# Dummy products of TensorE round the first maximum rows of a gated cross-attention and mixture-of-experts block

## What was changed

Five dummy products are put between the context products and the transposition of the first maximum rows, and the dummy products behind the transposition become four instead of three.

```diff
             context(1)
+            spin(sring[1], 5)
             max_rows(0)
-            spin(sring[1], 3)
+            spin(sring[1], 4)
             pe.wait_ge(d_wv, 16)
             pe.wait_ge(drained, DRAIN[("mt", 0)] + 1)
             pe.wait_ge(m_ready, ROWS_DONE[0])
```

## The program it belongs to

```python
# x (4, 512, 128), ctx (4, 77, 128), 16 heads of 8, 8 experts of 64, top 2, a shared expert of 128
q = layernorm(x) @ W_Q + b_Q;  k = ctx @ W_K + b_K;  v = ctx @ W_V + b_V     # split into heads
sim = einsum('bhqd,bhkd->bhqk', q, k) / sqrt(8)
attn = softmax(where(mask, neg_inf, sim))
x = x + tanh(g_xattn) * (merge(einsum('bhqk,bhkd->bhqd', attn, v)) @ W_O + b_O)
h = layernorm(x)
rw = softmax over the top 2 of (h @ Wr + expert_bias), scattered to 8 experts
x = x + tanh(g_ffn) * (sum_e rw_e * (silu(h @ Wg_e) * (h @ Wu_e)) @ Wd_e + silu(h @ Sg) * (h @ Su) @ Sd)
```

## The kernel as it stood

| | before |
|---|---|
| time, median of 3 runs | 161.13 us (160.96 to 161.38) |
| profiled execution, own time | 160.56 us |
| its span | 158.8 us |
| PE busy | 144.5 us (91%) |
| DVE busy | 114.4 us (72%) |
| ACT busy | 73.6 us (46%) |
| mean granted clock | 0.989 |

### One profiled run, no edit

One profiled execution on the slowest core, in us unless ns is written; L12 is line 12 of the kernel. 1 busy time (PEld: TensorE's weight loads), 2 busy tenths in 40 slices (PEclk: granted clock), 3 DMA queues, 4 the chain that ended last, 5 costly groups with the idle time before them and its releaser, 6 DMA issues.

```text
span 158.8 us, 2703 instructions
## 1 busy us (share of the span) xinstructions
PE 144.5 (91%) x912; PEld 103.2 (65%) x912; DVE 114.4 (72%) x318; ACT 73.6 (46%) x130; POOL 48.6 (31%) x90
## 2 busy tenths in 40 slices
PE   6999997779998998989995989989999999999992
PEld 6866977767554464555631443269889798878892
DVE  1857898889996678888996158158769888865652
ACT  3229944761956555574448465381331141221310
POOL 7088100226732880304750004600046202600000
PEclk9999999789999999999999999999999999999999
DMA  4775003400043002410004500000900010010011
GB/s 114 208 183 135 8 0 87 108 6 0 6 110 88 0 2 70 99 33 2 0 8 143 121 0 0 4 0 9 241 18 6 0 66 0 23 45 4 0 68 66
DMA packets 9661, 8.27 MB, mean 52 GB/s; under 512 B 4411, under 2 KB 6575, under 8 KB 9647
## 3 DMA queue, kind: packets, MB, share of 16 engines
q1 hardware_dynamic: 8864, 7.85, 19.3%
q10 hardware_dynamic: 783, 0.25, 0.6%
HBM read 4.65 MB, written 1.08 MB: 36 GB/s over the span
## 4 chain that ended last, share of the span: by engine, by line
PE 62%; DVE 23%; ACT 7%; issue 3%; DMA 2%; POOL 1%; DVEq 0%; ACTq 0%
PE acc L1143 9%; PE dring L1181 9%; DVE MX L810 8%; PE sring L1181 8%; PE sring L1127 6%; PE dring L1223 6%; PE acc L1223 4%; PE dring L1109 3%; PE post L1153 3%; DVE XN L762 3%; PE dring L1097 2%; ACT QX L689 2%; DMA MASKT<-in_mask_BxS_bk 2%; ACT PROB L649 2%; DVE ST L745 2%
## 5 line engine op out<-in xcount | busy, mean ns | idle before, releaser
L649 ACT ACTIVATE PROB<-sring 128x512 f32<-128x512 f32 (+1 forms) x40 | 23.1, 592 | 15.2 <-PE sring L1127 15.1
L810 DVE TENSOR_REDUCE MX<-dring 128x6 f32<-128x462 f32 (+1 forms) x48 | 25.4, 577 | 4.1 <-PE dring L1109 4.0
L699 ACT ACTIVATE XNT<-sring 128x512 f32<-128x512 f32 x20 | 12.0, 598 | 32.3 <-PE sring L1181 32.3
L1143 PE MATMUL acc<-PROB,VBD 128*32 128x512 f32 x192 | 24.9, 603 | 0.0
L1127 PE MATMUL sring<-QX,KX 128*128 128x512 f32 (+1 forms) x48 | 20.8, 477 | 3.3 <-ACT QX L689 1.7
L1127 PEld LDWEIGHTS sring<-QX,KX 128*128 128x128 f32 (+1 forms) x48 | 8.3, 189 | 21.3 <-issue 10.9
L1109 PE MATMUL dring<-KX,QX 96*128 96x308 f32 (+1 forms) x80 | 17.4, 315 | 1.7 <-ACT KX L640 1.2
L1109 PEld LDWEIGHTS dring<-KX,QX 96*128 96x128 f32 x80 | 12.8, 190 | 4.5 <-DVE MX L810 1.9
L496 POOL TENSOR_TENSOR EX<-EULER,DM 128x4 f32<-128x4 f32 x4 | 4.0, 1011 | 32.7 <-DVE DM L893 32.7
L971 DVE TENSOR_TENSOR PROB<-AR,dring 128x512 f32<-128x512 f32 x16 | 11.0, 687 | 0.5
L448 POOL TENSOR_SCALAR VE<-MV 128x4 f32<-128x4 f32 x6 | 1.7, 287 | 30.9 <-DVE MV L748 30.9
(11 more groups left out here) (176 smaller groups left out, 300.9 us busy)
## 6 DMA issues: line engine op xcount, KB each, us to landing
QX<-rw_dram SPq DMA_DIRECT2D x4, 512.0 KB, 5.8
QX<-QH SPq DMA_DIRECT2D x24, 64.0 KB, 2.0
X<-in_x SPq DMA_DIRECT2D x4, 256.0 KB, 2.9
QX<-QL SPq DMA_DIRECT2D x12, 64.0 KB, 2.0
out<-XN SPq DMA_DIRECT2D x3, 256.0 KB, 2.3
WGU<-in_L_ffn_Wg SPq DMA_DIRECT2D x1, 256.0 KB, 4.4
WGU<-in_L_ffn_Wu SPq DMA_DIRECT2D x1, 256.0 KB, 4.4
WD<-in_L_ffn_Wd SPq DMA_DIRECT2D x1, 256.0 KB, 2.9
```

The costliest lines, as they stand in the source:

```text
L649: act.activation(PROB[0:rows, n % PR], sring[n % 2][0:rows, :], ACT.Exp, scale=DH ** -0.5).then_inc(exp_ready, 1)
L699: act.activation(SL[:, n % 2], sring[n % 2][:], ACT.Silu).then_inc(silu_ready, 1)
L810: v.tensor_reduce(MX[:, b, t, h0:h1], bank[:, 0:(h1 - h0) * LK].rearrange("p (h k) -> p h k", k=LK), AX.X, ALU.max).then_inc(drained, 1)
L1143: pe.matmul(bank[GR * k:GR * k + GR, :], VBD[0:rows, b % QB, c, half, at:at + GR], PROB[0:rows, (CH * b + i) % PR], start=(part == 0), sto ...
```

## Expected

TensorE and VectorE were taken to share the bounding path between 26 and 40 us. Of 1.6 us gained on TensorE about 1.1 passes VectorE, less 0.15 for the pushed transposition: 0.95 us, so 160.2 us, range 159.3 to 161.5.

## On the chip

New time over old: 0.9942, so faster.

The kernel with the change takes 160.19 us (159.73 to 160.57, 6 executions), against 161.11 us (160.77 to 161.38, 6 executions) before. The ratio is 0.9942, with a 95% interval of 0.9922 to 0.9963.

What follows compares the result with a forecast made beforehand.

Steps and rivals of the forecast that it cites:

- Its mechanism: Round the first transposition: dummy products fill TensorE's 0.94 us pause, fuller pauses keep the clock up, later products run quicker.
- its sum: 1.6 us gained on TensorE, about 1.1 us let through by VectorE, less 0.15 us for the pushed transposition: 0.95 us.
- the products behind the pauses gain 1.6 us on TensorE: After the pauses, at full clock: value products save 0.84 us, key products 0.57 us, a score product about 0.2 us.
- the second wait: TensorE's 0.89 us wait before the first score product, for rows VectorE copies; the clock falls about 0.3 us after.
- VectorE lets about 1.1 us of it through: VectorE idled only 0.46 us before the value rows and as long before the keys, so 1.1 of 1.6 us passes.
- the pushed transposition costs 0.15 us: Five dummy products, about 1.2 us, overfill the 0.94 us pause and delay the transposition 0.1 to 0.25 us; 0.15 counted.
- The four dummy products behind the transposition cost nothing: Before the first score product: they take about 1.1 us and end before VectorE's rows are in place.
- The other side: Rival: clock falls anyway or some microseconds later, leaving the delay and a slow stretch, about 161.6 us; slower given 0.16.

## Afterwards

### Why the prediction was right, and what it left out

The forecast was 160.2 us within 159.3 to 161.5 us, and 160.19 us was measured. Its mechanism was right. The agreement to 0.01 us is luck: all 17 counted executions of the change have a median of 160.00 us, and 45 of the kernel before one of 161.04 us. Two things that its sum left out, the longer slow stretches before and the falls that remain after, have opposite signs and cancelled in part (21 x (161.24 - 160.70) / 45 = 0.25 us against 6 x (160.31 - 159.95) / 17 = 0.13 us, by the counts and medians below).

**The main cause.** The whole gain is TensorE's clock. Without the five dummy products the granted clock fell to its lower level of 1.2 GHz, 0.50, in six of seven profiles, between 28 and 30.3 us, in or just behind the two pauses of 0.94 and 0.89 us round the first transposition; in all four profiles with the five it was 1.00 from 28 to 34 us. The mean clock, which does not say where a loss lies, bears it out in more executions. Of 45 timed executions of the kernel before, 21 had a mean clock of 0.989 (median 160.70 us), 21 one of 0.979 or 0.976 (161.24 us), and only three kept it up (159.92 us). With the change, 17 executions gave eleven that kept it up (159.95 us) and six with one fall (160.31 us), which the profile of one of them shows some microseconds later. An execution of the old kernel that keeps the clock takes the time of such a one of the new: the dummy products give nothing but the clock. That they act by the delay alone is unlikely: the transposition starts only 0.11 us later (27.90 - 25.15 = 2.75 us behind the context products, against 27.43 - 24.79 = 2.64 us), and the kernel before lost the clock in executions whose context products began anywhere from 24.79 to 25.78 us. With only the five before the transposition the kernel took 160.13 us, with only the fourth one behind it 160.72 us, at a ratio of 0.9987 (0.9961 to 1.0012) that is not clear of 1.

**Step: the products behind the pauses gain 1.6 us on TensorE.** Right. These are the context products, the first maximum of element 1 and the first weighted values in the profiled execution before, on PE:

```profile
24.79 0.69 PE L1072 MATMUL post<-AI,CTX 77*128 77x154 f32 x4
...
35.77 0.62 PE L1109 MATMUL dring<-KX,QX 96*128 96x308 f32 x3 [1.19 <-ACT KX L640]
...
42.55 1.06 PE L1143 MATMUL acc<-PROB,VBD 128*32 128x512 f32 x8
```

From the context products to the first maximum of element 1 it took 35.77 - 24.79 = 10.98 us with a fall, and another execution of the same kernel without one took 34.60 - 25.16 = 9.44 us: 1.54 us. (The prediction put the fall 0.3 us behind the second wait; it came 0.4 us behind it, at 29.7 us.)

**Step: VectorE lets about 1.1 us of it through.** Right in kind, a little high for the one fall meant. From the context products to the first weighted values, 7 us further on, the same two executions differ by 17.76 - 16.83 = 0.93 us, and a second profile of the kernel before with one fall by 17.88 - 16.83 = 1.05 us. With the clock kept up, VectorE works nearly without a break from the copied maximum rows to the layer norm of element 2. These are its first take-overs of keys and value rows there in the profiled execution of the change, without a wait for TensorE:

```profile
30.95 0.47 DVE L786 TENSOR_TENSOR KF<-dring,BK 96x308 f32<-96x308 f32 x1
...
32.30 0.69 DVE L801 TENSOR_TENSOR VBD<-dring,BD 128x512 f32<-128x512 f32 x1
```

In the kernel before, the take-over of the value rows (L801) waited 0.46 us for TensorE and that of the keys (L786) 0.53 us:

```profile
31.00 0.47 DVE L786 TENSOR_TENSOR KF<-dring,BK 96x308 f32<-96x308 f32 x1 [0.53 <-PE dring L1087]
```

Their sum, 0.99 us, is about what comes through. The prediction had these waits, as 0.46 us twice; what its 1.1 us had above that was taken from no row.

**Step: the pushed transposition costs 0.15 us.** Right in kind, half as large: without any fall the stretch from the context products to the first weighted values takes 16.91 us with the dummy products and 16.83 us without. That is 0.08 us. The first score product starts 0.08 us later too, 4.58 us behind the context products in two profiles of the change and 4.50 us in two of the kernel before. The four dummy products behind the transposition cost nothing, as forecast: TensorE still waits 0.66 us for VectorE's rows after them.

**What failed: one profile was taken for every execution.** The profile before shows a slow stretch of about 3.4 us. In 21 of the 45 executions the loss of clock was twice that by the mean (0.979 or 0.976), and two further profiles of the kernel before, at 0.979 and 0.977, have one stretch of about 6.8 us. It costs 18.06 - 16.83 = 1.23 us and 18.22 - 16.83 = 1.39 us at the first weighted values. The sum left this out, and so was too small on this side.

**The other side: the clock falls again later.** The prediction had this as its rival and put it at 161.6 us. It does happen: six of 17 executions of the change have the loss of one fall, and the profile of one of them has it behind the pause of 1.25 us before the first maximum of element 1. It costs only 160.31 - 159.95 = 0.36 us by the medians, and at the first weighted values 17.43 - 16.91 = 0.52 us in that profile and 17.16 - 16.91 = 0.25 us in one with the five dummy products alone. The slow stretch is 3.4 us long at both places, but VectorE had more work of its own at the later one: between 39 and 43 us it waited 0.21, 0.34 and 0.17 us for TensorE in the profile with the fall, and once, 0.30 us, in one without, where the early fall made it wait the 0.99 us above. So the two prices differ by what VectorE covers and not by the clock, as these waits have it; no run tested that alone. With four more dummy products in that pause too, no fall was seen in five executions, at 159.82 us; with six falls in 17 executions without them, that can be chance (0.11). Filling it in the kernel before gave 161.02 us and a ratio of 1.0008 (0.9981 to 1.0035), since the early fall stayed. One more execution of the change, left out of the counts, took 162.21 us at a mean clock of 0.976; no profile shows where it lost the clock, so a longer loss can remain with the change.

The mix gives the size. Weighted by the counts, the kernel before is at (21 x 161.24 + 21 x 160.70 + 3 x 159.92) / 45 = 160.90 us, and the change at (11 x 159.95 + 6 x 160.31) / 17 = 160.08 us: 0.82 us of the 0.92 us between the first medians, and inside the interval of 0.37% to 0.78%.

**Short pauses were enough.** No pause of TensorE between 25 and 40 us of the profile before is longer than 1.2 us, and still the clock fell. The Trainium skill, in "TensorE: Matmul & The Clock Gate", section "A second HAM failure mode: psum-queue depth-cycling", says that frequent short idles between groups of matmuls can make the clock go down and up again. The profile before agrees: 0.94 and 0.89 us of waiting, with three dummy products between, were followed by 0.50. But the same pauses were followed by 1.00 in one of five profiles of that kernel.

**What stays open.** It is not known why one profiled execution of the same program kept the clock through the same pauses (159.98 us) and others did not. The Trainium skill, in "TensorE: Matmul & The Clock Gate", section "What's actually happening", says that the window in which TensorE's activity is watched runs freely and isn't set back when a kernel starts, so that the point of the switch varies; the spread of the falls over executions fits that, and no run here shows it directly. Whether the fourth dummy product behind the transposition brings anything is open too.

### What to carry to other kernels

Before a fall of TensorE's clock is priced from one profile, look at the mean granted clock of every timed execution: here it sorted the old kernel into medians of 159.92, 160.70 and 161.24 us, and the profile showed only the middle one. (Single executions of the last two groups overlap: 160.39 to 161.42 and 161.01 to 161.53 us.) Dummy products that end when the awaited data is about ready cost little (0.08 us here) and can be worth a slow stretch, but the price of a fall seems to be what the engine behind TensorE leaves uncovered: 0.93 and 1.05 us where VectorE waited for TensorE, 0.25 and 0.52 us where it had work of its own. Fill the pauses in the order of the program: here the later one alone gave a ratio of 1.0008, and with the first one filled as well no fall was seen in five executions.

### What the runs showed of the hardware that had not been expected

Whether the clock falls, and for how long, differed from execution to execution of one program. The kernel before had a mean clock of 1.0 in three of 45 executions, 0.989 in 21 and 0.979 or 0.976 in 21. Its five profiles have no slow stretch once, one of about 3.4 us twice and one of about 6.8 us twice. In the long stretch of the execution at 161.06 us the clock stayed low (0.51 on average from 28 to 34 us) while TensorE was busy in 5.46 of these 6 us.
